# Scratch written a tile earlier, one transfer for the right sides, and row copies in DRAM, in a three-layer interaction kernel

## What was changed

1. The tile's own rows are 40 (the 39 and the first again) in every part of the pair products; all 39 rows are repeated three times behind them in the scratch (157 rows for 60), and partition p reads rows p, p+3, ..., p+18, so that the right side is one transfer of 128 partitions in pieces of 2 KB, where it was three transfers of 39 partitions with 14 KB each. The layer 0 weights are laid out to match.
2. Each row quad of a tile is also written 8 times to a second scratch (`x0c`). A spread reads from it in one transfer of 128 partitions, 8 partitions a copy; before, it was two transfers of 64 partitions, all of one half from the same row quad.
3. Store, repeat and copy of tile k+3 are issued in step k, behind the sides of tile k+2; the gathers run four tiles ahead instead of three.
4. ScalarE takes the left sides of tile k+2 after the last rounding of layer 1 of tile k.

```diff
-PAIR_ROWS = BLOCKS * FIELDS
-L0_TAIL = (BLOCKS - 1) * FIELDS
-SCRATCH_ROWS = FIELDS + BLOCKS * SPREAD
 OWN_ROWS = FIELDS + 1
-WRAP = SCRATCH_ROWS - OWN_ROWS
+PAIR_ROWS = BLOCKS * OWN_ROWS
+L0_TAIL = (BLOCKS - 1) * OWN_ROWS
+REPEATS = 3
+COPIES = 16
+SCRATCH_ROWS = OWN_ROWS + REPEATS * FIELDS
...
+        x0c = nc.dram_tensor("x0c", (TILES, COPIES, QUADS, QUAD * COLS), f32, kind="Internal").ap()
...
-            def wrap(k):
+            def store(k):
 
                 n = k % GATHERED_RING
                 sp.wait_ge(s_gathered[n], 16 * GATHERS * (k // GATHERED_RING + 1))
                 sp.dma_start(rows_of(k, 0, OWN_ROWS).rearrange("(p x) -> p x", p=GATHER),
                              gathered[:, n, :, :].rearrange("p g d -> p (g d)")).then_inc(s_written, 16)
+
+            def repeat(k):
+
                 sp.wait_ge(s_written, 16 * (k + 1))
-                sp.dma_start(rows_of(k, OWN_ROWS, SCRATCH_ROWS).rearrange("(a b) -> a b", a=16),
-                             rows_of(k, 1, 1 + WRAP).rearrange("(a b) -> a b", a=16)).then_inc(s_wrapped, 16)
+                piece = FIELDS * COLS // 16
+                after, once = rows_of(k, OWN_ROWS, SCRATCH_ROWS), rows_of(k, 1, OWN_ROWS)
+                sp.dma_start(bass.AP(after.tensor, after.offset, [[piece, 16], [FIELDS * COLS, REPEATS], [1, piece]]),
+                             bass.AP(once.tensor, once.offset, [[piece, 16], [0, REPEATS], [1, piece]])).then_inc(s_repeated, 16)
+
+            def copy(k):
+
+                for a in range(2):
+                    start = rows_of(k, QUAD * a, SCRATCH_ROWS)
+                    quads = bass.AP(start.tensor, start.offset, [[0, COPIES // 2], [2 * QUAD * COLS, QUADS], [1, QUAD * COLS]])
+                    sp.dma_start(x0c[k, COPIES // 2 * a:COPIES // 2 * (a + 1), :, :], quads).then_inc(s_copied[k % 4], 16)
 
             def sides(k):
 
-                sp.wait_ge(s_wrapped, 16 * (k + 1))
+                sp.wait_ge(s_repeated, 16 * (k + 1))
                 if k >= 2:
                     sp.wait_ge(s_mm[0], k - 1)
                 for n in range(BLOCKS):
-                    part = slice(FIELDS * n, FIELDS * (n + 1))
-                    sp.dma_start(left_sb[part, k % 2, :], rows_of(k, 0, FIELDS).rearrange("(h c) -> h c", c=COLS)).then_inc(s_sides[k % 2], 16)
-                for n in range(BLOCKS):
-                    part = slice(FIELDS * n, FIELDS * (n + 1))
-                    start = rows_of(k, SPREAD * n, SCRATCH_ROWS)
-                    windows = bass.AP(start.tensor, start.offset, [[COLS, FIELDS], [1, SPREAD * COLS]])
-                    sp.dma_start(right_sb[part, k % 2, :, :].rearrange("p c s -> p (c s)"), windows).then_inc(s_sides[k % 2], 16)
+                    part = slice(OWN_ROWS * n, OWN_ROWS * (n + 1))
+                    sp.dma_start(left_sb[part, k % 2, :], rows_of(k, 0, OWN_ROWS).rearrange("(h c) -> h c", c=COLS)).then_inc(s_sides[k % 2], 16)
+                start = rows_of(k, 0, SCRATCH_ROWS)
+                windows = bass.AP(start.tensor, start.offset, [[COLS, 128], [BLOCKS * COLS, SPREAD], [1, COLS]])
+                sp.dma_start(right_sb[:, k % 2, :, :], windows).then_inc(s_sides[k % 2], 16)
 
             def spread(k, q):
 
                 if k > 0:
                     sp.wait_ge(s_prod[2], PAIRS * (k - 1) + 2 * q + 2)
-                for a in range(2):
-                    h = 2 * QUAD * q + QUAD * a
-                    sp.dma_start(x0_rows[HALF * a:HALF * (a + 1), QUAD * q:QUAD * (q + 1), :].rearrange("p c s -> p (c s)"),
-                                 rows_of(k, h, h + QUAD).unsqueeze(0).broadcast_to([HALF, QUAD * COLS])).then_inc(s_x0[q], 16)
+                if q == 0:
+                    sp.wait_ge(s_copied[k % 4], 2 * 16 * (k // 4 + 1))
+                copies = x0c[k, :, q, :].unsqueeze(1)
+                sp.dma_start(x0_rows[:, QUAD * q:QUAD * (q + 1), :].rearrange("p c s -> p (c s)"),
+                             copies.broadcast_to([COPIES, 128 // COPIES, QUAD * COLS])).then_inc(s_x0[q], 16)
...
             for k in range(TILES):
                 if k + 2 < TILES:
-                    wrap(k + 2)
                     sides(k + 2)
+                if k + 3 < TILES:
+                    store(k + 3)
+                    repeat(k + 3)
+                    copy(k + 3)
                 if k + 1 < TILES:
                     for q in range(QUADS):
                         spread(k + 1, q)
...
-                        gather(k + 3, g)
+                        gather(k + 4, g)
...
                     if j == 4:
                         take_z2(k - 1)
-                    if j == 5:
-                        take_left(k + 2)
+                take_left(k + 2)
                 take_z1(k)
```

More of the change, by code:

```diff
@@ L139, in build @@
         s_written = sem("rows_written_to_scratch")
-        s_wrapped = sem("rows_wrapped")
+        s_repeated = sem("rows_repeated")
+        s_copied = [sem(f"row_copies_written{n}") for n in range(4)]
         s_sides = [sem(f"sides_loaded{n}") for n in range(2)]
@@ L239, in _ @@
             sp.dma_start(w_whole[2][:, :, :].rearrange("p c s -> p (c s)"), w2_whole).then_inc(s_wwhole, 16)
-            wrap(0)
+            store(0)
+            repeat(0)
+            copy(0)
             sides(0)
@@ L244, in _ @@
                 spread(0, q)
-            wrap(1)
+            store(1)
+            repeat(1)
+            copy(1)
             sides(1)
@@ L252, in _ @@
             sp.dma_start(dense_sb[:, :], dense).then_inc(s_top, 16)
+            store(2)
+            repeat(2)
+            copy(2)
             for k in range(TILES):
                 if k + 2 < TILES:
-                    wrap(k + 2)
                     sides(k + 2)
+                if k + 3 < TILES:
+                    store(k + 3)
+                    repeat(k + 3)
+                    copy(k + 3)
                 if k + 1 < TILES:
@@ L289, in _ @@
             pool.wait_ge(s_index, 1)
-            for k in range(3):
+            for k in range(4):
                 for g in range(GATHERS):
@@ L448, in product @@
                 if la == 1 and j % 2 == 0:
-                    dve.wait_ge(s_x0[j // 2], 2 * 16 * (k + 1))
+                    dve.wait_ge(s_x0[j // 2], 16 * (k + 1))
                 if j == 0:
@@ L536, in take_left @@
                     return
-                act.wait_ge(s_sides[k % 2], 2 * BLOCKS * 16 * (k // 2 + 1))
+                act.wait_ge(s_sides[k % 2], (BLOCKS + 1) * 16 * (k // 2 + 1))
                 if k > 0:
@@ L677, in by_distance @@
     def by_distance(w, distances):
-        full = np.where(distances[:, :, None], w, np.zeros_like(w))
-        return full.reshape(FIELDS, BLOCKS, SPREAD * SIZE).transpose(1, 0, 2).reshape(PAIR_ROWS, SPREAD * SIZE)
+        full = np.zeros((OWN_ROWS, *w.shape[1:]), w.dtype)
+        full[:FIELDS] = np.where(distances[:, :, None], w, full[:FIELDS])
+        return full.reshape(OWN_ROWS, SPREAD, BLOCKS, SIZE).transpose(2, 0, 1, 3).reshape(PAIR_ROWS, SPREAD * SIZE)
     other = (h + j) % FIELDS
```

## What the kernel has to compute

```python
# e: (1024, 39, 16), gathered from 39 tables by ids
x0 = xk = e
for idx, (W, b) in enumerate([(w0, b0), (w1, b1), (w2, b2)]):   # W: (39, k, 128)
    z = relu(einsum('bhd,bkd,hks->bsd', x0, xk, W) + b[None, :, None])
    if idx != 2:
        xk, rest = z[:, :64, :], z[:, 64:, :]
        direct.append(rest)
    else:
        direct.append(z)
z = sum(concatenate(direct, axis=1), axis=-1)                   # (1024, 256)
h = concatenate([z, dense_ctx], axis=1)                         # (1024, 272)
h = maximum(h @ W_top1 + b_top1, 0); h = maximum(h @ W_top2 + b_top2, 0)
y = h @ W_top3
```

## Where the time went without the edit

| | |
|---|---|
| time, median of 3 | 2033.93 us (2028.48 to 2034.14) |
| profiled execution, its own time | 2027.82 us |
| span in the profile | 2026.0 us |
| granted TensorE clock, mean | 0.824 |
| TensorE busy | 1362.5 us (67%) |
| VectorE busy | 1127.2 us (56%) |
| GpSimd busy | 1000.7 us (49%) |
| ScalarE busy | 675.8 us (33%) |
| DMA, hardware queue | 238.03 MB, 53.7% of 16 engines |
| ScalarE idle ahead of `take_left`, released by the right-side transfers | 624.8 us, 32 times |
| chain that ended last, largest shares | DMA 38%, issue 24%, POOL 23% |

### One profiled run, no edit

One profiled execution on the slowest core, in us unless ns is written; L12 is line 12 of the kernel. 1 busy time (PEld: TensorE's weight loads), 2 busy tenths in 40 slices (PEclk: granted clock), 3 DMA queues, 4 the chain that ended last, 5 costly groups with the idle time before them and its releaser, 6 DMA issues.

```text
span 2026.0 us, 12724 instructions
## 1 busy us (share of the span) xinstructions
PE 1362.5 (67%) x4188; PEld 834.0 (41%) x4188; DVE 1127.2 (56%) x964; ACT 675.8 (33%) x774; POOL 1000.7 (49%) x612
## 2 busy tenths in 40 slices
PE   1277665687667776666876757765668775678698
PEld 0144334444334443333443434433334443444365
DVE  1366545565445665455664466654566364666583
ACT  1134222343323343223432333432243332334342
POOL 6165445564445654455643456544556344655262
PEclk9698777888779887778887878877788887788798
DMA  7755446655446554456554465554565535665460
GB/s 177 150 123 127 101 100 132 146 114 123 103 99 144 126 125 105 102 126 146 120 126 98 95 146 127 124 106 102 124 145 122 123 82 111 146 135 116 107 141 1
DMA packets 53689, 241.49 MB, mean 119 GB/s; under 512 B 14123, under 2 KB 24107, under 8 KB 29270
## 3 DMA queue, kind: packets, MB, share of 16 engines
q1 hardware_dynamic: 43382, 238.03, 53.7%
q0 software_dynamic: 10240, 2.64, 1.4%
HBM read 237.99 MB, written 3.94 MB: 119 GB/s over the span
## 4 chain that ended last, share of the span: by engine, by line
DMA 38%; issue 24%; POOL 23%; PE 8%; SPq 3%; ACT 3%; DVE 1%; POOLq 0%; ACTq 0%
DMA right_sb<-x0t 17%; POOL low L286 16%; DMA gathered<-in_table,index_sb 11%; POOL gathered L275 7%; DMA x0t<-gathered 4%; DMA x0t<-x0t 3%; PE z_ps L337 2%; ACT high L551 2%; SPq L214 2%; DMA x_rows<-x0t 2%; SPq L219 1%; PE z_ps L359 1%; PE z_ps L345 1%; PE z_ps L316 1%; DVE kept L465 1%
## 5 line engine op out<-in xcount | busy, mean ns | idle before, releaser
L286 POOL TENSOR_TENSOR low<-kept,high 128x1024 fp32r<-128x1024 f32 x288 | 690.9, 2400 | 946.4 <-ACT high L551 918.8
L345 PE MATMUL z_ps<-high,w_high 128*128 128x512 f32 x960 | 438.9, 457 | 572.5 <-ACT high L551 572.3
L465 DVE TENSOR_TENSOR kept<-x_rows,z_ps 128x1024 f32<-128x1024 f32 x448 | 535.2, 1213 | 298.8 <-ACT z_ps L554 253.3
L345 PEld LDWEIGHTS z_ps<-high,w_high 128*128 128x128 f32 x960 | 196.5, 205 | 673.3 <-ACT high L551 577.2
L346 PE MATMUL z_ps<-high,w_low 128*128 128x512 f32 x960 | 408.2, 425 | 0.0
L359 PE MATMUL z_ps<-low,w_high 128*128 128x512 f32 x960 | 381.5, 478 | 36.9 <-POOL low L286 36.9
L551 ACT ACTIVATE high<-kept 128x1024 fp32r<-128x1024 f32 x288 | 304.6, 1058 | 266.5 <-DVE kept L465 153.9
L485 DVE TENSOR_TENSOR right_sb<-right_sb,spare_ps 117x2048 f32<-117x2048 f32 x64 | 126.5, 2017 | 469.7 <-ACT spare_ps L540 469.7
L337 PE MATMUL z_ps<-kept,w_whole 128*128 128x512 f32 (+1 forms) x640 | 340.2, 653 | 4.4 <-DVE kept L465 4.4
L275 POOL DMA_INDIRECT gathered<-in_table,index_sb x320 | 309.6, 968 | 62.0 <-issue 50.8
L475 DVE TENSOR_TENSOR low<-passing_ps,high 128x1024 fp32r<-128x1024 f32 x192 | 234.2, 1220 | 97.7 <-ACT high L551 48.9
(11 more groups left out here) (22 smaller groups left out, 153.7 us busy)
## 6 DMA issues: line engine op xcount, KB each, us to landing
x_rows<-x0t SPq DMA_DIRECT2D x320, 512.0 KB, 9.7
right_sb<-x0t SPq DMA_DIRECT2D x96, 546.0 KB
left_sb<-x0t SPq DMA_DIRECT2D x96, 78.0 KB
gathered<-in_table,index_sb POOLq DMA_INDIRECT x320
x0t<-gathered SPq DMA_DIRECT2D x32, 80.0 KB, 1.8
x0t<-x0t SPq DMA_DIRECT2D x32, 40.0 KB, 2.0
kept<-in_w_split SPq DMA_DIRECT2D x1, 1024.0 KB, 10.7
kept<-in_w_split SPq DMA_DIRECT2D x1, 896.0 KB, 8.4
```

The source lines that it names most:

```text
L286: nc.gpsimd.tensor_tensor(low_of(k, la, j), product_of(k, la, j), high_of(k, la, j).bitcast(f32), ALU.subtract).then_inc(s_low_gpsimd[la], 1)
L345: nc.tensor.matmul(z, w_high[la][0:p, 2 * i + n, :], moving, start=(j == 0 and n == 0), stop=False)
L465: nc.vector.tensor_tensor(product_of(k, la, j), x0_rows[:, 2 * j:2 * j + 2, :], xk, ALU.mult).then_inc(s_prod[la], 1)
```

## Expected

The DMA was to bound the kernel, about 38 us a tile, 42.5 us with waiting; 18.5 us saved over 31 tile steps is 573 us, from 2034 to about 1460 us, range 1365 to 1590.

## On the chip

Run time went down by 28.7%.

| | before | after |
|---|---|---|
| time, median | 2033.3 us (4 runs) | 1449.26 us (4 runs, 1445.17 to 1453.58) |
| ratio after / before | | 0.7131, 95% interval 0.7103 to 0.716 |
| span in the profile | 2026.0 us | 1450.8 us |
| granted TensorE clock, mean | 0.824 | 0.955 |
| TensorE busy | 1362.5 us (67%) | 1294.5 us (89%) |

The kernel is 28.7% shorter. The engines do the same work; VectorE and GpSimd are busy for as long as before, TensorE for 68 us less, at the higher granted clock.

The account below looks back on a forecast made before the run.

Parts of the forecast that it names:

- the mechanism that was forecast: Gather, store and repeat a tile ahead, ScalarE's take behind layer 1's last rounding: the serial wait for the sides leaves the path.
- 42.5 us forecast: Mid-run tile time after the change, from 61.0 us before, estimated with some waiting of sides behind spreads.
- The place of the take: ScalarE's take of left sides moves behind the last rounding of layer 1; given no size of its own.
- the single right-side transfer: Wider right side on the DMA: 0.15 MB more per tile, priced at 222 GB/s.
- The sum: Whole run: 61.0 - 42.5 = 18.5 us over 31 tile steps is 573 us, from 2034 to about 1460 us.
- 38 us of busy DMA: DMA per tile: 33.2 us today plus 4.5 us for copies, longer repeat and wider right side.
- 4.5 us of waiting: Waiting that stays because products pace the spreads and sides queue behind them; lifts about 38 us to 42.5 us.
- all of the 19 us: ScalarE's 19.30 us idle at the left sides in the middle of layer 1, expected to leave the path entirely.
- The copies: Row copies to a second scratch, 0.65 MB a tile: expected to give nothing to a spread's rate, engines full at 0.99.
- The new limit: The DMA was expected to bound a tile after the change, busy about 38 us.
- 37.8 us for a tile without side transfers: Tile time read from the last tiles of the kernel before: 1979.79 - 1942.02.
- 1.5 us for gathers and pair products: Allowance for the gathers and pair products that the last tiles, without side transfers, also lack.

## Review

### Why the prediction was right, and where a step of it failed

**The main cause.** Before, every tile waited in series for the last gather, the store, the repeat of rows and the side transfers, with ScalarE idle for 19.3 us of 61.4 in the middle of layer 1 and the other engines stopped behind it. The new order (store, repeat and gathers a tile earlier, so that the sides start when the products of the tile before end, and left sides taken behind the last rounding) takes most of that out. Put alone into the old kernel it brought 2029 to 1596 us, 433 of the 584 us. The rest came from reading the right side in one transfer. The order is the mechanism that was forecast, and its direction and main cost were right. The time forecast, 1460 us, and the one measured, 1449 us, agree, and so does the tile: 42.5 us forecast, 41.2 to 41.4 us in the tile shown and 42.6 us on average in the middle of the run.

**The place of the take.** The forecast moved ScalarE's take of the left sides behind the last rounding of layer 1, as part of the mechanism and without a price. It has a large one: with only the take put back after pair 5 the kernel took 1656.6 us (one run), 207 us more. The sides land 8.5 us after ScalarE gets there, and a rounding that TensorE needs stands behind the wait.

**The step that failed: the single right-side transfer.** The sum charged it with 0.15 MB more at 222 GB/s, 0.7 us for a tile. It was a gain of 130 to 143 us for the run. With all of the order and the old transfers the kernel took 1596 us; with order and single right side, but no row copies, 1453.5 us. With the right side alone cut into three transfers again, it took 1578.8 or 1587.6 us for 1449.3. In the order of before, its time from issue to landing fell from 11.37 us to 7.10 us while its bytes grew. The order alone moves fewer bytes than the whole change, so that by the terms forecast it should have been no slower than 1460 us; it was slower by 136 us, because spreads and three side transfers in series took 38.5 us of each tile, and a tile 46.6 us.

**Where the sum was lucky.** The 42.5 us were made of 38 us of busy DMA and 4.5 us of waiting. Measured were 34.4 us of busy DMA and 7.0 us without, in a tile of 41.4 us: one term too large, the other too small. The bytes came as forecast, 8.4 MB a tile for 7.4 MB, but the busy time grew by 1.2 us (from 33.2) and not by 4.5 us, which goes with the faster right side. Nor did all of the 19 us leave the path: ScalarE still waits 6.1 us for the sides, and VectorE 3.1 us behind it.

**What makes the single transfer faster.** Not the pieces: read in 14 KB instead of 2 KB pieces the kernel took 1439.9 us (one run). Hardly idle engines: cut in three transfers of 48, 48 and 32 partitions it took 1578.8 us with all engines busy (share 1.09 over the stretch) at 228 GB/s, and in three of 40 it took 1587.6 us with a share of 0.67 at 225 GB/s. As one transfer of 128 partitions it moved 346 GB/s in its stretch. So one transfer over all partitions is what is fast; whether the loss of the others comes from their number or from the fewer partitions in each is not shown.

The Trainium skill, SBUF — State Buffer, section "Door 1: The DMA port swizzle (why `[64,N]` ≈ `[32,N]`)", says that a transfer to partitions 0 to 63 reaches 8 of 16 ports, at best about 218 GB/s. The old spreads, two transfers of 64 partitions, moved at 222 GB/s, which agrees and stands slightly over its figure. The Trainium skill, SBUF — State Buffer, section "Can I just issue two DMAs to hit both halves?", says that transfers to either half serialize, and that only one over all 128 partitions reaches all ports. The slower three parts and the faster single transfer agree with that; but the middle part (partitions 40 to 79, or 48 to 95) lies in both halves, and no stretch here tells its rate from that of the other two. The Trainium skill, DMA: Bandwidth & Descriptors, section "Why a DMA increments its semaphore by 16 and not by 1", has a transfer use the largest number of engines up to 16 that divides the outermost dimension on both sides, 10 for 40 partitions and 16 for 48. The shares of 0.67 and 1.09 agree. That ports are the reason is the page's; the runs show the rates, and that busy engines don't cure them.

**The copies.** Each row quad was also written 8 times to a second scratch, from which the spreads read. Forecast to give nothing to the rate of a spread, and so it is: 223 GB/s after, 222 before, and 1453.5 us without them against 1449.3 us with them, intervals overlapping. Writing them costs no time that can be measured either: they are issued after the sides have landed, where the DMA share is 0.36 (1027.0 to 1034.4).

**The new limit.** It was forecast to be the DMA. That is only a small part of it. After the change the DMA is busy for 34.4 us of 41.4 (0.83). With the spreads of all later tiles left out, 5.2 of 8.4 MB (every tile then multiplies the rows of tile 0), the kernel took 1413.5 us (one run), 36 us less, and a tile 39.6 us with ScalarE waiting 8.18 us for TensorE at the end of layer 1. So the spreads hold a tile up by 1.2 us on average, 1.8 us in the tile shown, and the rest is mostly the engines' own. Here the forecast had the right size without naming it the limit: 37.8 us for a tile without side transfers, and 1.5 us for gathers and pair products, are 39.3 us.

**The clock.** TensorE's busy time fell from 1362.5 to 1294.5 us for the same 4188 matmuls, as the mean granted clock rose from 0.824 to 0.955. In the kernel before, TensorE stood still in each wait for the sides, and the granted clock was at 0.50, its level of 1.2 GHz. After the change it still falls to that level in the tile shown, but for about 3 us, after TensorE was busy for 1.02 of 3 us. A stretch of the wait before, then two stretches after:

```profile
1011.00:1023.00 12.00, 0.00 (x0) 0.00 (x0) 0.00 (x0) 0.00 (x0) 0.00 (x0) 0.50 0.69 154
```

```profile
1014.00:1017.00 3.00, 1.02 (x3) 0.59 (x4) 2.71 (x3) 1.41 (x2) 2.82 (x3) 0.92 1.04 229
1017.00:1020.00 3.00, 3.00 (x8) 2.32 (x8) 0.35 (x2) 2.03 (x3) 2.84 (x2) 0.51 0.99 204
```

The higher clock came with the removed wait, and no run parts the two. The sum had no term for it; the price of 37.8 us for a tile, taken from tiles without such waits, was measured at a granted clock of 1.00 and held it already.

### What to carry to other kernels

When one late transfer stops every engine, move its issue to the first moment at which its buffer is free, and its consumer behind the last work that others wait for; each of the two was worth 207 us here (1863.8 to 1656.6 us for the earlier issue, 1656.6 to 1449.3 us for the later take). Price a transfer by its own shape, the number of parts and the partitions in each, as bytes and the mean rate of another transfer misled: one of 128 partitions took 7.1 us where three of 39 took 11.4 us. A DMA share of 0.99 tells that the engines are occupied, not that they move as much as they can.

### What the runs showed of the hardware that was not expected

- The same 16 engines at the same share moved 223 GB/s in a stretch of spreads (share 1.02) and 346 GB/s in a stretch with the single right side (share 1.04).
- The spreads after the change span 128 partitions too, and yet stay at 223 GB/s. Their outermost dimension is 16 copies with 8 partitions each, where the right side's is 128 partitions. Which engine writes which partition at a time may differ for the two; their source, the same 8 KB for 8 partitions, differs too. This is open, as no run laid the spreads out in another way.
- Without 5.2 MB of traffic a tile, the mean duration of a subtraction on GpSimd and of a product on VectorE stayed what it was: 2402 and 1214 ns, against 2399 and 1213 ns with it.
